# A two-layer graph kernel: filter weights in natural order, more filter jobs inside LayerNorm, paired maxima products, scatter columns between value gathers, filter refills spread evenly

**Profiler page.** How to read it: one execution, slowest core, us unless ns; L and a number is a source line. 1 busy time by engine, 2 the same in 40 slices (tenths; PEclk the granted TensorE clock), 3 DMA queues, 4 the chain that set the end, 5 groups by cost and what they waited for, 6 DMA issues and landing times.

```text
span 927.3 us, 9984 instructions
## 1 busy us (share of the span) xinstructions
PE 742.9 (80%) x3012; PEld 438.0 (47%) x3018; DVE 500.6 (54%) x1373; ACT 316.5 (34%) x710; POOL 558.7 (60%) x556
## 2 busy tenths in 40 slices
PE   0479769799999599999989933999576565899996
PEld 0257434366665385555457721444233232433785
DVE  7933641478877238886530000132476666799655
ACT  0451742667776200000421210000254444587012
POOL 5887772777777017777886784760477777653000
PEclk9999999999999759999999975999698989799999
DMA  9420694655669606665023004770366666553001
GB/s 234 126 39 4 221 303 149 159 138 157 167 160 329 207 16 191 197 189 158 4 38 92 3 3 127 208 210 11 111 183 189 186 185 190 169 149 113 1 1 56
DMA packets 61478, 124.52 MB, mean 134 GB/s; under 512 B 20756, under 2 KB 25157, under 8 KB 60176
## 3 DMA queue, kind: packets, MB, share of 16 engines
q0 software_dynamic: 28560, 69.11, 28.3%
q1 hardware_dynamic: 26522, 54.18, 18.3%
q10 hardware_dynamic: 6344, 0.59, 0.6%
HBM read 85.40 MB, written 38.25 MB: 133 GB/s over the span
## 4 chain that ended last, share of the span: by engine, by line
PE 44%; POOL 19%; DVE 12%; DMA 10%; issue 8%; ACT 6%; SPq 0%; DVEq 0%; ACTq 0%; POOLq 0%
POOL slots_dram L515 10%; PE PS L1490 8%; PE PS L1431 7%; PE PS L1275 5%; POOL ARENA L602 4%; PE PS L1533 4%; PE PS L1310 4%; DMA s_table<-ARENA 3%; DMA w_table<-WP 2%; DMA ARENA<-x_table,slots 2%; PE PS L1418 2%; PE PS L1334 2%; POOL BIG L589 2%; DVE ARENA L1203 2%; PE PS L1273 2%
## 5 line engine op out<-in xcount | busy, mean ns | idle before, releaser
L515 POOL DMA_INDIRECT slots_dram<-BIG,pos x160 | 193.6, 1210 | 70.9 <-issue 64.4
L1520 PE MATMUL PS<-ARENA,O 128*128 128x512 f32 x168 | 105.8, 715 | 58.8 <-ACT ARENA L788 58.7
L602 POOL DMA_INDIRECT ARENA<-x_table,slots x84 | 89.7, 1068 | 78.1 <-DMA x_table<-ARENA 38.4
L562 POOL DMA_INDIRECT logit<-s_table,gidx x88 | 85.6, 973 | 36.6 <-issue 26.6
L1490 PE MATMUL PS<-BIG,ARENA 128*128 128x512 f32 x160 | 72.7, 610 | 30.3 <-DMA BIG<-in_L_gnn_W_dram 30.3
L1431 PE MATMUL PS<-ARENA,O 128*128 128x512 f32 x176 | 95.8, 637 | 1.0 <-DVE ARENA L1106 1.0
L1275 PE MATMUL PS<-wf,WO 128*125 128x512 f32 x160 | 87.7, 630 | 10.2 <-DVE WO L922 10.2
L788 ACT ACTIVATE ARENA<-ARENA,slots 128x128 f32<-128x128 f32 x252 | 81.9, 388 | 7.1 <-DVE ARENA L1191 7.0
L572 POOL DMA_INDIRECT ARENA<-v_table,gidx x48 | 51.0, 1062 | 54.7 <-DVE ARENA L1106 43.4
L665 ACT ACTIVATE WP<-PS,rcut 125x512 f32<-125x512 f32 x80 | 55.3, 691 | 72.6 <-PE PS L1275 59.9
L1057 DVE TENSOR_REDUCE cmax_all<-PS 128x8 f32<-128x1024 f32 x44 | 53.9, 1224 | 35.7 <-PE PS L1360 35.4
(11 more groups left out here) (291 smaller groups left out, 1374.3 us busy)
## 6 DMA issues: line engine op xcount, KB each, us to landing
w_table<-WP SPq DMA_DIRECT2D x80, 224.0 KB
BIG<-in_L_gnn_W_dram SPq DMA_DIRECT2D x17, 256.0 KB, 2.6
s_table<-ARENA SPq DMA_DIRECT2D x3, 1280.0 KB
s_table<-ARENA SPq DMA_DIRECT2D x3, 1220.0 KB
slots_dram<-BIG,pos POOLq DMA_INDIRECT x160, 2.6
BIG<-in_L_gnn_W_dram SPq DMA_DIRECT2D x5, 512.0 KB, 3.6
w_table<-WP SPq DMA_DIRECT2D x80, 26.0 KB
BIG<-in_L_gnn_Wqkv_dram SPq DMA_DIRECT2D x4, 512.0 KB, 12.2
```

Of the source, the lines that this page charges most:

```text
L515: pool.indirect_dma_start(out=slots_dram[k][:, :], out_offset=bass.IndirectOffsetOnAxis(ap=pos[:, k, c:c + 1], axis=0), in_=pack[k][:, c, ...
L562: pool.indirect_dma_start(out=logit[:, c, :], out_offset=None, in_=s_table[:, :], in_offset=bass.IndirectOffsetOnAxis(ap=gidx[:, 2, c:c + ...
L602: pool.indirect_dma_start(out=xg[:, c % XR, :, :].rearrange("p j f -> p (j f)"), out_offset=None, in_=x_table[:, :], in_offset=bass.Indire ...
L1520: pe.matmul(scatter_bank(tile), O[:, c % 4, :], M[:, c % 3, 1:5, :].rearrange("p m f -> p (m f)"), start=False, stop=False)
```

**Starting point.**

- measured time: 923.04 us (920.96 to 925.11)
- profiled execution, own time: 929.08 us
- its span: 927.3 us
- TensorE busy: 742.9 us, 80%
- GpSimd busy: 558.7 us, 60%
- VectorE busy: 500.6 us, 54%
- ScalarE busy: 316.5 us, 34%
- mean granted TensorE clock: 0.934
- chain that ended last: PE 44%; POOL 19%; DVE 12%; DMA 10%; issue 8%; ACT 6%
- idle time of the W2 products (line 1490) behind the load of the last W2 rows: 30.3 us

**Computes.**

```python
h = jnp.maximum(_layernorm(x), 0.0)
x = x + attention_layer(h)      # layer 0
h = jnp.maximum(_layernorm(x), 0.0)
x = x + message_layer(h)        # layer 1

# attention_layer: q, k, v = layer_norm(h) @ Wqkv + bqkv, 8 heads
a  = einsum('ehd,ehd->eh', q[src], k[dst]) + dist_attn + path_attn
mx = segment_max(a, dst);  e = exp(a - mx[dst]);  s = segment_sum(e, dst)
agg = segment_sum(v[src] * (e / s[dst])[:, :, None], dst)
h1 = h + agg @ Wo + bo
return h1 + gelu(layer_norm(h1) @ W1 + b1) @ W2 + b2

# message_layer, with sj, vj = projections of h gathered at src, u = unit vector of the edge
hh = softplus(f_ij @ Wf1 + bf1) - log 2
W  = (hh @ Wf2 + bf2) * rcut_ij[:, None]      # only the first 4*128 columns reach the output
m_s = stack(sj*Y0, vj.u / sqrt 3) * W[:, 0:256]          # scalars, two per feature, interleaved
m_v = stack(sj*u, vj*Y0) * W[:, 256:512]                 # vectors, two per feature, interleaved
agg = segment_sum(concat(m_s, m_v), dst)
S, V = two small projections each (softplus between those of S)
```

**Change tried.**

1. Wf2 is loaded straight into its place, columns in their natural (interleaved) order; VectorE no longer reorders it. The bias is loaded as columns, split into three bf16 parts by GpSimd, turned by TensorE and copied by ScalarE. The layer 1 loop reads the filter rows with a stride of two elements.
2. Sixteen jobs run within LayerNorm in place of ten, and the stage before the maxima ends at job 26 in place of 34, so ten jobs run there.
3. The two half products of each pair of chunks become one product against a block matrix, 44 in all; subtraction and exponential go in three steps in place of six.
4. One scatter column of layer 1 is issued after every fourth value gather from the 22nd on, 17 in all, and the other 63 behind the gathers.
5. The 44 filter refills are spread over chunks 6 to 76 in place of one for each of chunks 6 to 49. The kept vector products move one chunk later.
6. Some semaphores are merged, and a few loads are issued in another order.

```diff
-    FIRST_JOBS, EARLY_JOBS, QUAD_JOBS = 10, 34, 4
+    FIRST_JOBS, EARLY_JOBS, QUAD_JOBS = 16, 26, 4
     WS = 3
     WR = 40
     XR = 6
+    SCATTER_EVERY = 4
     QB = 15
...
-        def mx_rows(n):
-
-            b, z = n // 2, n % 2
-            p0, p1 = QB * b, min(QB * (b + 1), PAIRS)
-            return logit[:, 2 * p0 + z:2 * p1:2, :]
-
-        def mx_banks(n):
-
-            return (6, 7, 4, 5, 2, 3)[n]
+        def mx_rows(b):
+
+            return logit[:, 2 * QB * b:2 * min(QB * (b + 1), PAIRS), :]
+
+        def mx_bank(b):
...
+        def refilled(c):
+
+            return max(0, min(CH - WR, (c - XR) * (CH - WR) // (CH - XR - 8)))
...
+            sp.dma_start(wf2[:, :], A["L1_gnn_Wf2"][:, 0:FW]).then_inc(S("ld_wf2"), 16)
+            fill(0)
...
+            pool.memset(cm2[:, :, :, :], 0.0)
+            pool.wait_ge(S("ld_bf2"), 16)
+            for part in range(BROWS):
+                link(pool.tensor_copy(out=bf_parts[:, :, part], in_=bf_col[:, :]))
+                if part < BROWS - 1:
+                    link(pool.tensor_tensor(out=bf_col[:, :], in0=bf_col[:, :], in1=bf_parts[:, :, part], op=ALU.subtract))
             pool.sem_inc(S("edge_consts"), 1)
-            scatter_edges(0, W0)
+            pool.wait_ge(S("packed"), 1)
+            pool.wait_ge(S("filled0"), 16)
+            for c in range(EC):
+                scatter_column(0, c)
...
+            pool.wait_ge(S("packed"), 2)
+            pool.wait_ge(S("filled1"), 16)
             for c in range(CH0):
                 if c >= VR and c % 2 == 0:
                     pool.wait_ge(S("msg_done"), c - VR + 4)
                 pool.indirect_dma_start(out=v_buf(c), out_offset=None, in_=v_table[:, :],
                                         in_offset=bass.IndirectOffsetOnAxis(ap=gidx[:, 0, c:c + 1], axis=0)
                                         ).then_inc(S(f"v_in{c % VR // 2}"), 16)
-
-            scatter_edges(1, W1)
-
-
+                if c >= VR and (c - VR) % SCATTER_EVERY == 0:
+                    scatter_column(1, (c - VR) // SCATTER_EVERY)
+            for c in range(-(-(CH0 - VR) // SCATTER_EVERY), EC):
+                scatter_column(1, c)
             reload(1)
...
-                    pool.wait_ge(S("m_done"), c - XR + 1)
+                    pool.wait_ge(S("read_done"), c - XR + 1)
                 pool.indirect_dma_start(
                     out=xg[:, c % XR, :, :].rearrange("p j f -> p (j f)"), out_offset=None, in_=x_table[:, :],
                     in_offset=bass.IndirectOffsetOnAxis(ap=slots1[:, c, 1:2].bitcast(I32), axis=0)
                 ).then_inc(S(f"x_in{c % XR // 2}"), 16)
-                if c >= XR and c - XR + WR < CH:
-                    filters_in(c - XR + WR)
+                for n in range(refilled(c), refilled(c + 1)):
+                    filters_in(WR + n)
 
 
...
-            filter_jobs(range(3))
+            filter_jobs(range(4))
+            act.wait_ge(S("bias_ps"), 1)
+            act.activation(bf2[:, :], PS[0:BROWS, 5, :], ACT.Copy).then_inc(S("bias_sb"), 1)
+            filter_jobs(range(4, 6))
             sqrt_var(1)
             act.preload_act_table_set("natural_log_exp_and_others")
-            filter_jobs(range(3, 5))
+            filter_jobs(range(6, 12))
             sqrt_var(2)
             act.preload_act_table_set("natural_log_exp_and_others")
-            filter_jobs(range(5, FIRST_JOBS))
+            filter_jobs(range(12, FIRST_JOBS))
+            logarithm(waiting.pop())
             act.wait_ge(S("ld_small"), 96)
             link(act.activation(qk_bias[:, 0:KT], qk_bias[:, 0:KT], ACT.Copy, scale=float(D) ** -0.5))
...
+            act.wait_ge(S("mc_done"), 1)
+            act.activation(cm2[P // 2:, :, 1, :].rearrange("p c h -> p h c"), cmax[P // 2:, :, :], ACT.Copy).then_inc(S("cm_sb"), 1)
+            for b in range(MXB):
+                act.wait_ge(S("shifted"), b + 1)
+                act.activation(mx_rows(b), mx_rows(b), ACT.Exp).then_inc(S("exp_done"), 1)
...
-            chunk_tiles(0)
-
-            dve.wait_ge(S("ld_wf2"), 32)
-            for b, at in enumerate((2 * C, 0, 1, 2 * C + 1)):
-                for dst, src in ((wf2, wfr), (bf2_rest, bfraw)):
-                    link(dve.tensor_copy(out=dst[:, b * C:(b + 1) * C], in_=src[:, at:at + 2 * C - 1:2]))
-            dve.wait_ge(S("edge_consts"), 1)
-            for part in range(3):
-                link(dve.tensor_copy(out=bf2_part, in_=bf2_rest))
-                link(dve.tensor_copy(out=bf2[32 * part:32 * part + 1, :], in_=bf2_part))
-                if part < 2:
-                    link(dve.tensor_tensor(out=bf2_rest, in0=bf2_rest, in1=bf2_part, op=ALU.subtract))
-            dve.sem_inc(S("wf2_done"), 1)
...
+            hidden(0)
+            chunk_tiles(0)
+            hidden(1)
...
-            hidden(0)
             row_stats(h0)
-            hidden(1)
+            hidden(2)
             normalise(2, h0, hn, "hn1")
+            hidden(3)
...
+            dve.tensor_copy(out=cm2[0:P // 2, :, 0, :].rearrange("p c h -> p h c"), in_=cmax[0:P // 2, :, :]).then_inc(S("cm_sb"), 1)
+            for b in range(MXB):
                 width = min(QB, PAIRS - QB * b)
                 dve.wait_ge(S("mx_mm"), QB * b + width)
-                mx = PS[:, mx_banks(n), 0:width * H].rearrange("p (c h) -> p c h", h=H)
-                lg = mx_rows(n)
-                dve.tensor_tensor(out=lg, in0=lg, in1=mx, op=ALU.subtract).then_inc(S("shifted"), 1)
-            dve.wait_ge(S("exp_done"), 2 * MXB)
+                mx = PS[:, mx_bank(b), 0:width * 2 * H].rearrange("p (c h) -> p c h", h=H)
+                dve.tensor_tensor(out=mx_rows(b), in0=mx_rows(b), in1=mx, op=ALU.subtract).then_inc(S("shifted"), 1)
+            dve.wait_ge(S("exp_done"), MXB)
...
+            def filters(c):
+
+                return w_buf(c).rearrange("p (b f a) -> p a b f", b=2, a=2)
+
+            def keep_vectors(c):
+
+                dve.wait_ge(S("m_done"), c + 1)
+                dve.tensor_tensor(out=vector_kept(c), in0=xg[:, c % XR, 2:4, :],
+                                  in1=filters(c)[:, 1, 1:2, :].to_broadcast([P, 2, C]), op=ALU.mult).then_inc(S("read_done"), 1)
+
             for c in range(CH):
-                W = w_buf(c).rearrange("p (b f) -> p b f", b=4)
+                W = filters(c)
                 x = xg[:, c % XR, :, :]
                 m = M[:, c % 3, :, :]
                 u = [slots1[:, c, 3 + i:4 + i] for i in range(3)]
...
                 dve.wait_ge(*w_landed(c))
                 if c >= 3:
                     dve.wait_ge(S("agg1_mm"), c - 2)
-                dve.tensor_tensor(out=m[:, 0:2, :], in0=W[:, 0:2, :], in1=x[:, 0:1, :].to_broadcast([P, 2, C]), op=ALU.mult
+                dve.tensor_tensor(out=m[:, 0:7:6, :], in0=W[:, 0, :, :], in1=x[:, 0:1, :].to_broadcast([P, 2, C]), op=ALU.mult
                                   ).then_inc(S("t_done"), 1)
                 dve.wait_ge(S("dot_a"), c + 1)
-                dve.scalar_tensor_tensor(out=m[:, 5, :], in0=x[:, 2, :], scalar=u[1], in1=m[:, 5, :],
+                dve.scalar_tensor_tensor(out=m[:, 4, :], in0=x[:, 2, :], scalar=u[1], in1=m[:, 4, :],
+                                         op0=ALU.mult, op1=ALU.add).then_inc(S("dot"), 1)
+                if c:
+                    keep_vectors(c - 1)
+                dve.wait_ge(S("dot"), 2 * c + 1)
+                dve.scalar_tensor_tensor(out=x[:, 0, :], in0=x[:, 3, :], scalar=u[2], in1=m[:, 4, :],
                                          op0=ALU.mult, op1=ALU.add).then_inc(S("dot"), 1)
                 one_hot(c)
-                dve.wait_ge(S("dot"), 2 * c + 1)
-                dve.scalar_tensor_tensor(out=x[:, 0, :], in0=x[:, 3, :], scalar=u[2], in1=m[:, 5, :],
-                                         op0=ALU.mult, op1=ALU.add).then_inc(S("dot"), 1)
-                dve.tensor_tensor(out=vector_kept(c), in0=x[:, 2:4, :], in1=W[:, 3:4, :].to_broadcast([P, 2, C]),
-                                  op=ALU.mult)
                 dve.wait_ge(S("dot"), 2 * c + 2)
-                dve.tensor_tensor(out=m[:, 5:7, :], in0=W[:, 2:4, :], in1=x[:, 0:2, :], op=ALU.mult).then_inc(S("m_done"), 1)
-
+                dve.tensor_tensor(out=m[:, 4:6, :], in0=W[:, 1, :, :], in1=x[:, 0:2, :], op=ALU.mult).then_inc(S("m_done"), 1)
...
-            pe.wait_ge(S("wf2_done"), 1)
+            pe.wait_ge(S("edge_consts"), 1)
+            for b in range(FW // P):
+                ins = pe.matmul(PS[0:BROWS, 5, b * P:(b + 1) * P], bf_parts[:, b, :], ident_b[:, :], start=True, stop=True)
+            ins.then_inc(S("bias_ps"), 1)
+            pe.wait_ge(S("bias_sb"), 1)
+            pe.wait_ge(S("ld_wf2"), 16)
...
-            pe.wait_ge(S("ot_b"), QUADS0)
+            pe.wait_ge(S("lgt_sb"), QUADS0)
             pe.wait_ge(S("job_sb"), len(JOBS))
-            pe.wait_ge(S("mc_done"), 1)
+            pe.wait_ge(S("cm_sb"), 2)
             for p in range(PAIRS):
-                n = p // QB * 2
```

(81 more changed lines are left out.)

5 lines of the change are left out of this document (removed).

**Effect.** New time over old: 1.0189, so slower.

The changed kernel takes 940.49 us (937.34 to 942.24, four runs) against 922.34 us before (920.96 to 925.11, four runs, the three of the first table and one more): a ratio of 1.0189, 95% interval 1.0151 to 1.0227. It is slower by 18 us; the forecast was 31 us faster.

The account below looks back on a forecast made before the run. The prediction took a different limit in each stage and summed start 0, jobs -7, maxima products -9, scatter -1 and layer 1 loop -14 to -31 us: 892 us, 8 times in 10 between 878 and 910.

Parts of the forecast that it names:

- the start: Before the first transposes: some 6 us of VectorE reordering goes, hidden-layer steps and six jobs come ahead; 0 us, -4 to +4.
- The maxima products: Maxima stage: half of 176 matmul records at 0.108 us each take 9.5 us, copying the maxima about 0.5; -9 us.
- The layer 1 loop: Layer 1 loop: refills spread evenly, 2.3 us a chunk for 70 chunks, then 8 at 2.06; 178 us for 193, taken as -14.
- The scatter: Aggregation and tail before W2: GpSimd is saturated, its summed work unchanged, 17 columns ahead delay the gathers; -1 us.
- The jobs: Stage before the maxima: six jobs fewer come later, at about 1.1 us of TensorE work a job; -7 us.
- The named way to slower: Filter-row stride of two slows three VectorE products per chunk, 0.4 us each; 100 us against gains of 30, 990 us; slower 0.04.

**Why the prediction was wrong.**

The forecast was 892 us, 31 us faster; measured was 940.5 us, 18 us slower. Two costs that the sum did not hold are the cause, 21.4 and 9.6 us, and together they are larger than everything that the change gained.

**The main cause: the bias product of 3 rows.** The change keeps the three bf16 parts of the filter bias in 3 rows in place of rows 0, 32 and 64 of 65. The prediction took the price of a filter job from the kernel before (about 1.1 us) and asked only how many jobs move where. But the job itself became dearer: 1.41 us in place of 1.08 at full clock, 0.33 us for each of 80, about 26 us if all of it showed. In the timeline the weights of the filter product, which loaded beside the 65-row bias product before, load only as the 3-row product ends, 0.35 us after it began, and the weights of the 3-row product wait in the same way for the product ahead of it. With 62 rows of zeros under the three, which are more rows for the same result, the job was 1.08 us again and the kernel took 919.1 us, 21.4 us less; the stage of the maxima, 23.0 us longer than before, was then 2.4 us longer. The Trainium skill, page "TensorEngine Tiling (Array Packing)", section "Key Properties", says that a change of the tiling mode drains the engine, while different tiles can load weights and multiply in parallel. The gap of each weight load on both sides of the 3-row product agrees with that, but no run here shows that the 3-row product changes the mode, nor at how many rows the behaviour changes. So the cost of the 3 rows is shown, and the reason inside the engine is not. A rival, that the stage of the maxima became longer because eight jobs were moved into it, fell: with them ahead of it again the kernel took 941.5 us.

**The second cause: loads of four-byte elements on the queue of an engine that the start waits for.** The prediction put the start at 0 us (between -4 and +4): 6 us of VectorE's reordering gone, and as much lost to hidden-layer steps and jobs now ahead. It went by the engines' work and left out what their queues issue. The change adds a load of 512 single elements (the bias as columns) and puts bf1 and Wf1 ahead of the 5,120 others of this kind. ScalarE then spent 14.4 us issuing the q/k bias, its first operation (the load of a function table) came at 31.8 us in place of 13.1, its first result for a filter job at 33.1 in place of 23.1, and the q/k products 17.1 us later than before. VectorE feels it at once, because the change lets it wait for the hidden layer ahead of the statistics; before, the statistics did not depend on ScalarE's jobs. With the other loads of this kind issued after ScalarE's first four jobs, the small weights of layer 1 later still, and the 65-row bias, the kernel took 909.5 us, 9.6 us less than with the bias alone, and the q/k products came at 61.6 us (60.0 before). So the 0 us for jobs and hidden layers was about right, and the loads were the error. Of the 14.4 and the 5.3 us that the q/k bias and the small weights held ScalarE no run tells which was worth how much. The Trainium skill, page "DMA: Bandwidth & Descriptors", section "Rules for kernel authors", says that a load whose last dimension isn't contiguous becomes one descriptor per element; the trace agrees: the queue of these loads carries 6,872 packets in place of 6,344, 528 more for the 512 elements added. The order of ScalarE's loads alone is not it: with bf1 and Wf1 behind them again the kernel took 940.1 us, and the 7.6 us stall stood at bf1. What in the queue was full isn't shown, nor what part SyncE's large loads have in it, which come in another order too (the DMA engines were 88% busy from 5 to 12 us, 100% before).

The 65-row bias alone also took 5.7 us off the start (q/k products at 71.4 us in place of 77.1); they are part of the first cause. With 3 rows all eight filter products of the start took 2.07 us, twice what they take later (1.12); with 65 rows four of the eight took the 1.02 us of later. The windows give a granted clock of 1.00 there in the changed kernel (33 to 77 us), so the halved rate shows in the durations alone.

**The maxima products, forecast at -9 us.** Mis-sized: -1.7 us for the stage. The prediction halved the count (176 to 88 matmul records) and kept 0.108 us each. But 19.0 us became 17.2, and even this was luck with the clock: the first 2.4 us ran at a granted clock of 0.89. At 0.50 a record over 128 rows took 0.213 us, just what two over 64 rows had taken, and with the 65-row bias, where the stretch ran wholly at 0.50, the 88 records took 18.9 us. The 64-row products on the upper and the lower half of the rows, issued in turn, had cost half a full one each, so that fusing two of them saves nothing.

**The layer 1 loop, forecast at -14 us.** The mechanism was right: with the refills spread evenly GpSimd's waits for VectorE are gone and a chunk takes 2.34 us (256 matmul records, four a chunk, in the 150 us from 685 to 835 in the trace), as forecast (2.3). The size was off, -7.6 us in the trace. The last 65 us of the loop before held about 36 chunks at 1.8 us, not 34 at 2.06, so there was less to win; and after, about 20 chunks, not 8, fall outside the refills' pace.

**The scatter, forecast at -1 us.** The argument that GpSimd is saturated and that its work only changes places held: the aggregation products took 121.2 us in place of 97.1, and from their end to W2 it was 103.7 us in place of 131.0. With the columns put back behind the gathers, on the 65-row bias, the kernel took 925.4 against 919.1 us, so that they are worth up to 6 us. About 2 us lie ahead of W2 and 3 behind its start, which is at full granted clock where TensorE no longer stands idle for 27 us ahead of it; the rest of the difference lies in a part of the trace that the edit doesn't touch. The second part was left out.

**The jobs, forecast at -7 us.** With the bias at 65 rows the two stages together are 11 us shorter than before (177.9 in place of 188.9 us, from the value products to the maxima products). The gain was there, and the 3-row product covered it.

**The named way to slower,** the stride of two in the filter rows, cost nothing: the products of 256 elements that read them took 421 and 418 ns on average, before 417 and 414.

The kernel with both causes repaired, 909.5 us, is at 0.984 of the one before. What still parts it from 892 us is mostly the maxima products (some 7 us) and the layer 1 loop (some 6 us).

**What to carry to other kernels.**

When a small operand of a product is packed anew, look at the trace for how its weight load and its neighbours' overlap, and price the job anew: fewer rows can be dearer, and rows of zeros can be the cheaper form. When an engine's result moves ahead of something on the path, read what that engine's queue issues first, not its busy time alone. And before two products are fused, check, at one and the same granted clock, whether the two halves did not already cost half each.

**What the runs showed of the hardware.**

- A bf16 product of 3 rows between products of 128 rows keeps the weight loads on both sides of it from overlapping: 0.33 us for each at full granted clock.
- One DMA issue of 1,024 four-byte elements held ScalarE's queue for 3.2 us in the kernel before and for 14.4 us in the changed one, where 640 more such elements and four small weight loads stood ahead of it.
- At a granted clock of 0.50, the records of two products over 64 rows each, on different halves of the rows, took 0.213 us together, and that of one over 128 rows 0.213 us.
- In the first 75 us all eight filter products behind 3-row bias products took 2.07 us, about twice what they took later (1.12 us), in each of three traces; behind 65-row ones four of the eight took 1.02 us, as later, in three of four traces.
- After an idle stretch of about 27 us, in whose last 15 us the granted clock stood at 0.50, the first 10 us of the W2 products had a mean granted clock of 0.72 and held 17 matmul records in place of 24.
